# A fused three-block layer: another order of the software-pipelined steps on every engine

### Which function is being tuned?

```python
# x: (64, 64, 128); ctx: (64, 128, 96)
def xattn(x, context):               # 16 heads of 64
    q, k, v = heads(x @ Wq), heads(context @ Wk), heads(context @ Wv)
    attn = softmax(einsum('bhid,bhjd->bhij', q, k) * scale)
    return merge(einsum('bhij,bhjd->bhid', attn, v)) @ Wo + bo

def attn(x):                         # 16 heads, causal, similarity of 5-level soft tree paths
    paths = sigmoid(x @ Wp + bp)
    agree = pq * pk + (1.0 - pq) * (1.0 - pk)
    sim = where(causal, cumprod(agree, -1).sum(-1) / 5, -inf)
    return merge(softmax(sim) @ heads(x @ Wv)) @ Wo

def ffn(x):                          # product keys: 8 heads, 32 x 32 experts, the best 10 of each head
    v1, i1 = top_k(q1 @ K1.T, 10); v2, i2 = top_k(q2 @ K2.T, 10)
    vals, best = top_k(all pairs v1 + v2, 10)
    h = gelu(x . W_down[expert]) * softmax(vals)
    return sum(h * W_up[expert])

x = x + xattn(layernorm(x), ctx)
x = x + attn(layernorm(x))
x = x + ffn(layernorm(x))
```

### What was edited?

The cyclic lists of all engines are put in another order and rotated; a step that moves round the end of the list gets a lag that is one less, which is the same place in time. The steps themselves are the same. Within the pass, on ScalarE e.gelu now stands ahead of k.shift; on TensorE x.q0 and x.q1 stand ahead of e.out, e.s1 ahead of x.q3, and x.s2 ahead of x.s0 and ahead of e.s2; the four head groups of the cross attention are taken in another order (x.p0, x.p2, x.p1, x.p3), on VectorE x.stats stands later and k.split ahead of x.low. Ten steps of the cross attention get another PSUM bank, and the waits for the banks are rewritten to suit.

```diff
--- before.py
+++ after.py
@@ -316,13 +316,12 @@
             steps = {}
 
             def x_turn(t):
-                after(pe, "y.u3", t - 1)
-                at_ends(pe, "t.div", t - 2)
-                at_ends(pe, "t.div", t - 3)
-                at_ends(pe, "t.div", t - 4)
-                at_ends(pe, "t.div", t - 5)
-                at_ends(pe, "t.div", t - 6)
-                at_ends(pe, "t.div", t - 7)
+                after(pe, "y.u1", t - 1)
+                at_ends(pe, "y.u1", t - 2)
+                at_ends(pe, "y.u1", t - 3)
+                at_ends(pe, "y.u1", t - 4)
+                at_ends(pe, "y.u1", t - 5)
+                at_ends(pe, "y.u1", t - 6)
                 pe.wait_ge(s["x.norm"], t + 1)
                 done("x.turn", pe.transpose(bank[BANK["x.turn"]][:, 0:128], xn[:, t % 2, :], ident[:]))
             steps["x.turn"] = x_turn
@@ -333,21 +332,22 @@
                         pe.wait_ge(s["x.high"], t + 1)
                         pe.wait_ge(s["x.low"], t + 1)
                     elif k == 1:
+                        after(pe, "y.u3", t - 1)
+                        at_ends(pe, "t.div", t - 2)
+                        at_ends(pe, "t.div", t - 3)
+                        at_ends(pe, "t.div", t - 4)
+                        at_ends(pe, "t.div", t - 5)
+                        at_ends(pe, "t.div", t - 6)
+                        at_ends(pe, "t.div", t - 7)
+                    elif k == 2:
                         after(pe, "y.res", t - 1)
                         at_ends(pe, "y.res", t - 2)
                         at_ends(pe, "y.res", t - 3)
                         at_ends(pe, "y.res", t - 4)
                         at_ends(pe, "y.res", t - 5)
                         at_ends(pe, "y.res", t - 6)
-                    elif k == 2:
-                        after(pe, "y.u2", t - 1)
-                        at_ends(pe, "y.u2", t - 2)
-                        at_ends(pe, "y.u2", t - 3)
-                        at_ends(pe, "y.u2", t - 4)
-                        at_ends(pe, "y.u2", t - 5)
-                        at_ends(pe, "y.u2", t - 6)
                     elif k == 3:
-                        pe.wait_ge(s["x.w1"], t + 1)
+                        pe.wait_ge(s["x.w2"], t + 1)
                     if t == 0:
                         pe.wait_ge(own["split_done"], 4)
                     pe.wait_ge(s["x.high"], t + 1)
@@ -365,9 +365,9 @@
                     elif k == 1:
                         pe.wait_ge(s["x.w3"], t + 1)
                     elif k == 2:
-                        pe.wait_ge(s["x.w2"], t + 1)
+                        pe.wait_ge(s["x.w1"], t + 1)
                     elif k == 3:
-                        pe.wait_ge(s["x.e2"], t + 1)
+                        pe.wait_ge(s["x.e0"], t + 1)
                     pe.wait_ge(s["ld.ct"], 16 * (t + 1))
                     for j in (2 * (k % 2), 2 * (k % 2) + 1):
                         pe.wait_ge(s[f"x.w{j}"], t + 1)
@@ -383,14 +383,14 @@
             def probs_turn(k):
                 def step(t):
                     if k == 0:
-                        pe.wait_ge(s["y.u1"], t + 1)
+                        pe.wait_ge(s["x.e1"], t + 1)
                     elif k == 1:
-                        pe.wait_ge(s["x.e1"], t + 1)
+                        pe.wait_ge(s["x.e3"], t + 1)
                     elif k == 2:
-                        pe.wait_ge(s["x.e3"], t + 1)
+                        after(pe, "t.div", t - 1)
+                        at_ends(pe, "x.e2", t)
                     elif k == 3:
-                        after(pe, "t.div", t - 1)
-                        at_ends(pe, "x.e0", t)
+                        pe.wait_ge(s["y.u2"], t + 1)
                     pe.wait_ge(s[f"x.n{k}"], t + 1)
                     for i in range(4):
                         mm = pe.transpose(bank[BANK[f"x.p{k}"]][:, i * 128:i * 128 + 128], p[:, k, i, :], ident[:])
@@ -466,7 +466,7 @@
 
             def feat_turn(t):
                 pe.wait_ge(s["t.path"], t + 1)
-                after(pe, "x.e0", t + 1)
+                after(pe, "x.e2", t + 1)
                 at_ends(pe, "y.u3", t)
                 pe.wait_ge(s["t.feat"], t + 1)
                 pe.nop(nofuse=True)
@@ -1129,48 +1129,48 @@
 
 
 PE_ORDER = {
-    "x.q2": 3, "t.turn": 4, "x.s0": 3, "t.pv": 4, "e.s2": 5, "x.s2": 3, "x.q3": 3, "e.s1": 5, "x.s1": 3, "e.s0":
-    5, "t.fturn": 4, "e.s3": 5, "x.s3": 3, "t.sim": 4, "e.s4": 5, "e.wturn": 6, "t.mix": 4, "x.p1": 3, "x.p2":
-    3, "t.cturn": 4, "e.s5": 5, "x.p3": 3, "t.out": 4, "y.m1": 3, "e.s6": 5, "y.m3": 3, "y.m2": 3, "k.turn": 4,
-    "e.s7": 5, "x.p0": 3, "k.key": 4, "x.turn": 2, "y.m0": 3, "e.hid": 4, "y.out": 3, "e.out": 6, "x.q0": 2,
-    "x.q1": 2,
+    "e.s2": 5, "e.s1": 5, "x.q3": 3, "x.s1": 3, "e.s0": 5, "t.fturn": 4, "e.s3": 5, "x.s3": 3, "t.sim": 4,
+    "e.s4": 5, "e.wturn": 6, "t.mix": 4, "x.p0": 3, "e.s5": 5, "t.cturn": 4, "x.p2": 3, "t.out": 4, "x.p1": 3,
+    "e.s6": 5, "y.m0": 3, "y.m2": 3, "y.m1": 3, "k.turn": 4, "e.s7": 5, "x.p3": 3, "k.key": 4, "y.m3": 3,
+    "x.turn": 2, "e.hid": 4, "y.out": 3, "x.q0": 2, "x.q1": 2, "e.out": 6, "x.q2": 2, "t.turn": 3, "x.s2": 2,
+    "t.pv": 3, "x.s0": 2,
 }
 ACT_ORDER = {
-    "t.norm": 4, "x.w1": 3, "x.w2": 3, "t.sb": 4, "t.pexp": 4, "t.v": 4, "k.eb": 5, "x.e0": 3, "k.lnz": 5,
-    "e.x2": 5, "e.x1": 5, "x.e2": 3, "e.x0": 5, "t.fsb": 4, "e.x3": 5, "x.e1": 3, "t.exp": 4, "x.e3": 3, "e.x4":
-    5, "x.t1": 3, "t.csb": 4, "x.t2": 3, "x.t3": 3, "e.x5": 5, "e.x6": 5, "k.norm": 4, "y.u1": 3, "k.high": 4,
-    "y.u3": 3, "x.norm": 2, "x.t0": 3, "y.u2": 3, "e.x7": 5, "y.u0": 3, "x.high": 2, "k.shift": 4, "e.gelu": 4,
-    "x.w0": 2,
+    "t.pexp": 4, "x.e2": 3, "k.lnz": 5, "e.x2": 5, "e.x1": 5, "x.e0": 3, "e.x0": 5, "t.fsb": 4, "e.x3": 5,
+    "x.e1": 3, "t.exp": 4, "e.x4": 5, "x.e3": 3, "x.t0": 3, "t.csb": 4, "e.x5": 5, "x.t2": 3, "x.t1": 3, "e.x6":
+    5, "k.norm": 4, "y.u2": 3, "k.high": 4, "y.u0": 3, "y.u1": 3, "x.t3": 3, "x.norm": 2, "e.x7": 5, "y.u3": 3,
+    "x.high": 2, "e.gelu": 4, "k.shift": 4, "x.w0": 2, "x.w1": 2, "t.norm": 3, "x.w2": 2, "t.sb": 3, "k.eb": 4,
+    "t.v": 3,
 }
 DVE_ORDER = {
-    "x.x0": 3, "e.add": 7, "k.z": 5, "t.path": 4, "x.x2": 3, "x.w3": 3, "e.w2": 5, "e.w1": 5, "x.x1": 3, "x.r2":
-    3, "x.r0": 3, "x.stats": 1, "e.w0": 5, "e.w3": 5, "x.x3": 3, "x.r1": 3, "e.gate": 6, "x.r3": 3, "t.div": 4,
-    "e.w4": 5, "t.res": 4, "e.w5": 5, "k.low": 4, "e.w6": 5, "k.top": 4, "x.low": 2, "k.split": 4, "e.w7": 5,
-    "y.res": 3, "k.cand": 4,
+    "e.add": 7, "k.z": 5, "t.path": 4, "x.x0": 3, "x.w3": 3, "e.w2": 5, "x.r2": 3, "e.w1": 5, "x.x1": 3, "x.r0":
+    3, "e.w0": 5, "e.w3": 5, "x.x3": 3, "x.r1": 3, "e.gate": 6, "t.div": 4, "e.w4": 5, "x.r3": 3, "t.res": 4,
+    "e.w5": 5, "x.stats": 1, "k.low": 4, "e.w6": 5, "k.top": 4, "k.split": 4, "x.low": 2, "e.w7": 5, "y.res": 3,
+    "k.cand": 4, "x.x2": 2,
 }
 POOL_ORDER = {
-    "e.a7": 6, "x.root": 2, "t.feat": 4, "x.n0": 3, "x.n2": 3, "e.a1": 5, "x.n1": 3, "x.n3": 3, "e.a2": 5,
-    "k.root": 4, "e.a3": 5, "e.a4": 5, "e.a5": 5, "k.inner": 4, "e.a6": 5, "t.root": 3,
+    "e.a7": 6, "t.feat": 4, "x.n2": 3, "x.n0": 3, "e.a1": 5, "x.n1": 3, "e.a2": 5, "x.n3": 3, "k.root": 4,
+    "e.a3": 5, "e.a4": 5, "e.a5": 5, "k.inner": 4, "e.a6": 5, "t.root": 3, "x.root": 1,
 }
 SP_ORDER = {
-    "ld.ct": 2, "st.y": 7, "ld.c": 2, "ld.x": 0, "k.kturn": 4, "ld.xr": 2,
+    "st.y": 7, "ld.ct": 2, "ld.c": 2, "k.kturn": 4, "ld.x": 0, "ld.xr": 2,
 }
 
 
 BANK = {
-    "x.q2": "x0", "t.turn": "t0", "x.s0": "t1", "t.pv": "t0", "e.s2": "f0", "x.s2": "x0", "x.q3": "x1", "e.s1":
-    "f1", "x.s1": "x1", "e.s0": "f0", "e.s3": "f1", "x.s3": "x0", "e.s4": "f0", "e.wturn": "f1", "x.p1": "x1",
-    "x.p2": "x0", "t.cturn": "t0", "e.s5": "f1", "x.p3": "t1", "t.out": "t0", "y.m1": "x1", "e.s6": "f0",
-    "y.m3": "t1", "y.m2": "x0", "k.turn": "t0", "e.s7": "f1", "x.p0": "x1", "k.key": "t0", "x.turn": "t1",
-    "y.m0": "x1", "e.hid": "f0", "y.out": "x1", "e.out": "f1", "x.q0": "t1", "x.q1": "x1",
+    "e.s2": "f0", "e.s1": "f1", "x.q3": "x1", "x.s1": "x1", "e.s0": "f0", "e.s3": "f1", "x.s3": "x0", "e.s4":
+    "f0", "e.wturn": "f1", "x.p0": "x1", "e.s5": "f1", "t.cturn": "t0", "x.p2": "t1", "t.out": "t0", "x.p1":
+    "x0", "e.s6": "f0", "y.m0": "x1", "y.m2": "t1", "y.m1": "x0", "k.turn": "t0", "e.s7": "f1", "x.p3": "t1",
+    "k.key": "t0", "y.m3": "t1", "x.turn": "x0", "e.hid": "f0", "y.out": "x1", "x.q0": "x0", "x.q1": "t1",
+    "e.out": "f1", "x.q2": "x1", "t.turn": "t0", "x.s2": "t1", "t.pv": "t0", "x.s0": "x0",
 }
 
 
-PE_VO = "x.s0"
-PE_KEYS = "x.p1"
-ACT_VO = "x.e0"
-ACT_KEYS = "x.t1"
-DVE_BIAS = "x.x0"
+PE_VO = "x.s2"
+PE_KEYS = "x.p0"
+ACT_VO = "x.e2"
+ACT_KEYS = "x.t0"
+DVE_BIAS = "x.x2"
 DVE_KEYS = "t.div"
 DVE_DOWN = "k.top"
 
```

### What did one profiled run look like?

How to read it: one execution, slowest core, us unless ns; L and a number is a source line. 1 busy time by engine, 2 the same in 40 slices (tenths; PEclk the granted TensorE clock), 3 DMA queues, 4 the chain that set the end, 5 groups by cost and what they waited for, 6 DMA issues and landing times. The chain is left out here.

```text
span 1106.9 us, 36026 instructions
## 1 busy us (share of the span) xinstructions
PE 981.0 (89%) x12440; PEld 782.8 (71%) x12440; DVE 888.9 (80%) x2941; ACT 903.5 (82%) x2223; POOL 826.6 (75%) x871
## 2 busy tenths in 40 slices
PE   6869899999999999999999999999999999999865
PEld 5657677777777777777777777777777777777533
DVE  3266898888888888888888888888888888888773
ACT  3557888889898888898988889898888898988752
POOL 0316778788777788877778788777788887777765
PEclk9988999999999999999999999999999999999875
DMA  6000011110001111010011110001111010010000
GB/s 165 13 20 9 20 26 26 26 26 20 15 20 26 25 26 26 20 25 15 19 26 26 25 26 20 17 17 26 26 25 26 21 26 14 20 24 19 13 13 5
DMA packets 70369, 27.27 MB, mean 25 GB/s; under 512 B 47312, under 2 KB 69936, under 8 KB 70192
## 3 DMA queue, kind: packets, MB, share of 16 engines
q1 hardware_dynamic: 69152, 24.58, 9.5%
q10 hardware_dynamic: 1040, 0.39, 0.1%
HBM read 14.47 MB, written 2.10 MB: 15 GB/s over the span
## 5 line engine op out<-in xcount | busy, mean ns | idle before, releaser
L1120 POOL TENSOR_TENSOR wsum<-wsum,mw 128x1024 f32<-128x1024 f32 x192 | 453.1, 2360 | 5.6
L1012 DVE SCALAR_TENSOR_TENSOR mw<-psF,cut,ew 128x1024 f32<-128x1024 f32 x256 | 324.9, 1280 | 38.9 <-ACT ew L795 38.8
L795 ACT ACTIVATE ew<-psF,lnz 128x1024 f32<-128x1024 f32 x256 | 281.5, 1126 | 13.5 <-PE psF L589 10.7
L1071 POOL TENSOR_TENSOR p<-p,rrow 128x512 f32<-128x512 f32 x128 | 131.5, 1038 | 98.4 <-DVE rrow L894 98.4
L705 ACT ACTIVATE p<-psXT,negmax 128x128 f32<-128x128 f32 x512 | 181.8, 383 | 2.2 <-DVE negmax L885 2.1
L589 PE MATMUL psF<-sel,usT 128*128 128x512 f16 x512 | 159.0, 394 | 19.1 <-DVE mw L1012 16.8
L377 PEld LDWEIGHTS psXT<-cT,q 96*128 96x128 f32 x1024 | 131.5, 195 | 60.2 <-DVE q L626 40.1
L377 PE MATMUL psXT<-cT,q 96*128 96x128 f32 x1024 | 142.5, 283 | 31.8 <-DVE q L626 25.9
L705 ACT ACTIVATION_READ_ACCUMULATOR p<-psXT,negmax 128x1 f32 x512 | 115.1, 225 | 0.0
L418 PE MATMUL psXT<-pT,c 128*32 128x384 f32 x768 | 104.7, 501 | 0.6 <-ACT pT L622 0.6
L885 DVE TENSOR_REDUCE negmax<-psXT 128x4 f32<-128x512 f32 x128 | 85.9, 671 | 22.2 <-PE psXT L377 19.4
(11 more groups left out here) (134 smaller groups left out, 2373.4 us busy)
## 6 DMA issues: line engine op xcount, KB each, us to landing
cT<-cT_dram SPq DMA_DIRECT2D x32, 96.0 KB, 2.0
c<-c_dram SPq DMA_DIRECT2D x32, 96.0 KB, 2.1
x<-x_dram SPq DMA_DIRECT2D x32, 64.0 KB, 2.4
xr<-x_dram SPq DMA_DIRECT2D x32, 64.0 KB, 1.9
y_dram<-y SPq DMA_DIRECT2D x32, 64.0 KB, 1.5
wqT<-wqT_dram SPq DMA_DIRECT2D x1, 512.0 KB, 5.0
wo<-wo_dram SPq DMA_DIRECT2D x1, 512.0 KB, 6.6
wdT<-wdT_dram SPq DMA_DIRECT2D x1, 512.0 KB, 3.5
```

Source lines behind the costliest of these rows:

```text
L795: done(f"e.x{h}", act.activation(ew[:, h % NEW, :], bank[BANK[f"e.s{h}"]], ACT.Exp, bias=lnz[:, t % 4, h:h + 1]))
L1012: done(f"e.w{h}", dve.scalar_tensor_tensor(out=mw[:, h % NMW, :], in0=bank[BANK[f"e.s{h}"]], scalar=cut[:, t % 4, h:h + 1], in1=ew[:, h % ...
L1071: done(f"x.n{k}", pool.tensor_tensor(p[:, k, :, :], p[:, k, :, :], rrow[:, k, :].unsqueeze(2).to_broadcast([128, 4, M]), ALU.mult))
L1120: done(f"e.a{h}", pool.tensor_tensor(wsum[:, t % 2, :], mw[:, 0, :] if h == 1 else wsum[:, t % 2, :], mw[:, h % NMW, :], ALU.add))
```

### How long did it take before?

| | before |
|---|---|
| median of 3 executions | 1107.58 us (1107.39 to 1110.33) |
| the profiled execution: its time, its span | 1110.33 us, 1106.9 us |
| PE busy | 981.0 us (89%) |
| PE weight loads | 782.8 us (71%) |
| VectorE (DVE) busy | 888.9 us (80%) |
| ScalarE (ACT) busy | 903.5 us (82%) |
| GpSimd (POOL) busy | 826.6 us (75%) |
| DMA | 27.27 MB, mean 25 GB/s |

### What did the forecast say?

The prediction took the longest loop of waits in the four-engine ring as the bound: 1.9 us less 0.3 and 0.6 leaves 1.0, some 0.8 us per pass, 25 us in 31 passes, to 1083 us, range 1055 to 1112.

### Faster or slower?

The kernel now needs 1.1% more time.

The changed kernel takes 1119.72 us (median of 4, 1117.44 to 1122.17) against 1107.49 us for the kernel before in the same runs: ratio 1.0107, 95% interval 1.0075 to 1.0141. It is 12 us slower, where 1083 us was forecast. By a limit of 2% that is "same", which the forecast gave 0.12, but the interval lies clear above 1.

The account below looks back on a forecast made before the run.

Parts of the forecast that it names:

- a saving of 0.8 us in each of 31 passes: Steady part: of 1.9 us less 0.3 and 0.6 us, some 0.8 us per pass is gained, 25 us in all.
- ScalarE's 2.4 us wait: ScalarE stands 2.4 us per pass for k.split before k.shift; gelu put ahead fills it, freeing ScalarE 1.9 us earlier.
- the ring: PE, ScalarE, VectorE and POOL wait for each other in a ring; its longest loop of waits sets the 31.89 us pass.
- k.cand on VectorE would lose a few tenths: On VectorE, k.shift ending at 528.8 instead of 527.1 delays k.cand (started 528.75); priced at 0.3 us per pass.
- TensorE's step x.s1 would wait longer for the query copy x.w3: On PE, without filler e.s1 between x.q3 and x.s1, the 0.8 us wait grows by about 0.6 us.
- The remaining wait for e.hid: On ScalarE ahead of gelu: free from 524.08, input complete about 524.56, so 0.5 us of wait is left.
- Filling and draining: Start and end of the kernel, outside the steady passes: expected to stay about as they are.
- its rival: Longest loop runs through VectorE and PE, not ScalarE's gap: earlier gelu gives nothing, 1125 us at most; slower 0.18.
- its terms (0.3 and 0.6 us): In the rival, VectorE's 0.3 us and PE's 0.6 us come on top in each pass.
- Its limit of 1125 us: Longest time the rival allows, with 0.3 and 0.6 us added in each pass; slower given 0.18.

Follow-up runs that it names:

- the seven kernels of the table: Before 1107.49 us; changed 1119.72; changed with k.shift first 1115.39, x.q3 first 1125.23, x.root back 1108.99; before with gelu first 1108.79, x.root ahead 1122.41.

### Why was the prediction wrong?

The forecast was 1083 us, from a saving of 0.8 us in each of 31 passes (a pass is one turn of the engines' cyclic lists). The kernel took 1119.72 us, ratio 1.0107 (1.0075 to 1.0141). Below, a pass is "undisturbed" where TensorE keeps its upper clock: 31.89 us before, 32.10 us after.

**The main cause of the outcome** is a small step that moved on GpSimd, in the diff's POOL_ORDER; neither the list of moves ahead of the diff nor the forecast names it. x.root, 0.98 us in two small instructions, now stands ahead of the last add of the expert weights (e.a7, 2.35 us), so that add ends later. On VectorE, the small add inside k.cand (L991, 128x8, both inputs in SBUF) ended only when that GpSimd add had ended: it takes 0.53 us in the changed kernel and 0.17 us before, and it ends 0.03 us behind GpSimd's add. VectorE goes from there without a gap to e.add and the copy x.w3, for which TensorE waits. The late add reaches the pass this way and not through GpSimd's own next step, ahead of which GpSimd stands 2.45 us for VectorE. With x.root alone put back behind e.a7 the changed kernel took 1108.99 us (ratio 1.0018, 1.0000 to 1.0035), its undisturbed pass went from 32.10 to 31.78 us and L991 to 0.17 us; in 27 passes of the profiled execution that is 8.6 us, and 2.8 us more came from fewer stretches at the lower clock. With x.root alone put ahead in the kernel before, that took 1122.41 us (1.0136, 1.0121 to 1.0152), its undisturbed pass went from 31.89 to 32.30 us and L991 to 1.06 us. The Trainium skill, "SBUF — State Buffer", section "Who interferes with whom", says that a VectorE instruction with two SBUF inputs contends with a GpSimd instruction that reads SBUF, since its second input comes through the shared read interface, and that one with at most one SBUF input, outside the 2-port performance modes, doesn't. The trace agrees on both: L991 was held until the add's end, and the eight MAX8 ahead of it (L988, one input) took 1.18 us beside the same add, as before the change.

**The step that failed: ScalarE's 2.4 us wait taken for time on the ring.** The prediction said that gelu would fill the wait that ScalarE had ahead of k.shift (for k.split on VectorE), that ScalarE would be free 1.9 us earlier in each pass, with x.q0 and x.q1 ready on TensorE behind it, and that 0.8 us of it would reach the pass. The first part happened: the wait vanished, and gelu started before k.shift. But in the kernel before with that swap alone the pass was 31.90 us against 31.89, and the time 1108.79 us (ratio 1.0026, 1.0001 to 1.0050); ScalarE waited 0.8 us for e.hid, gelu's input, and 1.4 us for x.q0 instead. In the whole change x.q0 was ready but for 0.2 us in some passes, and ScalarE waited 2.1 us for k.cand. With k.eb, which waits for it, moved behind two other steps, 0.5 us of that wait was left, 1.3 us for TensorE's t.pv came up, and the time was 1121.16 us. ScalarE's main waits are 3.6 us a pass before and 3.8 us after. And where nothing held L991, in the changed kernel with x.root put back, the swap and all the rest of the new order together gave 0.11 us of undisturbed pass (31.78 against 31.89), not 0.8 us. The wait was slack: ScalarE, 87% busy, that reaches its work early stands elsewhere, and the size of the wait alone doesn't say what its removal gives.

**The smaller terms.** That k.cand on VectorE would lose a few tenths, since k.shift ends later, was right as an event (0.48 us of wait), but it was no cost by itself: in the kernel before with the swap alone a wait of 0.54 us left the pass at 31.90 us. In the changed kernel it cost nothing either, as L991 was held until GpSimd's add was done: with k.shift first again that wait was gone, L991 grew from 0.53 to 0.96 us, and the pass was 32.15 us. That TensorE's step x.s1 would wait longer for the query copy x.w3 was right: 1.2 us instead of 0.8 us, where 1.4 us was forecast. But the reason named, that e.s1 no longer fills the place between x.q3 and x.s1, was wrong: with x.q3 ahead of e.s1 again that wait was 1.8 us and the time 1125.23 us. The remaining wait for e.hid was put at 0.5 us and is 0.9 us.

**What the forecast left out: the clock.** TensorE's granted clock was 1.00 in the steady part before and fell to the lower level (1.2 GHz) for 3.4 us in 11 of 27 passes after, which makes nearly all of the 9.3 us that these 27 passes take beyond 27 x 32.10 us. In the 4 us behind e.add, just before it falls, TensorE was busy 2.41 us; before the change it was 3.19 us there. With the gelu swap alone undone it was 2.93 of 4 us, there was no such stretch, and the time was 1115.39 us (ratio 1.0073, 1.0028 to 1.0118; the interval overlaps that of the changed kernel). So the swap, which gives nothing to the pass, is a part of the change without which the clock didn't fall in the trace: TensorE then takes 0.8 us of its waiting earlier, ahead of t.turn, and not behind e.add. It isn't enough alone: in the kernel before, the swap alone left 2.90 of 4 us and no stretch, x.root ahead of e.a7 alone 2.77 of 4 us and three stretches; in the changed kernel with x.root put back it was 2.68 of 4 us, and eight stretches were left. What in the new order makes up the rest wasn't taken apart, and that this busy time is the cause is not shown.

**Filling and draining.** They were held to be unchanged. In the profiled executions the first e.add came 5.8 us earlier and the end took 3.2 us more. With the swap alone put into the kernel before the first e.add came 5.2 us later, and with the swap alone undone in the changed kernel 4.9 us later, each in a single trace, so no cause is shown for either.

**What the prediction had right** is in its rival: slower if the longest loop runs through VectorE and TensorE and not through ScalarE's gap. The loop does run through VectorE, but held by GpSimd, which the rival did not name, and its terms (0.3 and 0.6 us) are not those that count. Its limit of 1125 us does not follow from them either: 0.9 us in 31 passes is 28 us, to some 1135 us. (The pass of 31.89 us was read rightly, but from eight intervals between nine starts, not from nine passes.)

All the rest of the new order taken together shortens the pass slightly: with x.root back, the undisturbed pass is 31.78 us against 31.89 before, 3.0 us in 27 passes, and the eight low-clock stretches cost 6.5 us. Whether both undone together (x.root and the swap) would beat the kernel before wasn't tried.

### What carries over to other kernels?

In a software pipeline of several engines, a wait shows where an engine has slack, not what sets the period: before pricing its removal, find the steps on the loop, by following the engine that runs without gaps into the wait of the next one, and check that the engine freed has work ready. Compare the durations of the same small instruction before and after, not only the waits: here 0.17 against 0.53 us on one 128x8 add was the trace of the cause, and no wait named it. When an order is changed, look on GpSimd and VectorE for pairs that read SBUF at the same time, and keep a two-input VectorE step on the loop away from a long GpSimd step.

### What did the runs show of the hardware?

- A VectorE add with two SBUF inputs (128x8) took 0.17 us when GpSimd's 2.35 us add ended before it or within 0.1 us of its start, and 0.53, 0.96 or 1.06 us when that add ran on; in the held cases it ended 0.03 to 0.04 us behind it. Eight MAX8 with one SBUF input took 1.18 us beside the same add.
- A 3.4 us stretch at the lower TensorE clock (1.2 GHz) cost mostly 0.8 to 1.1 us of a 32 us pass. In the changed kernel TensorE had no gap longer than 1.2 us in any pass, and the clock fell in 11 of 27 all the same. In the seven kernels of the table the number of stretches went from 0 to 15 while TensorE's busy time in the 4 us behind e.add went from 3.19 to 2.13 us; whether the one makes the other was not tested.
